# The text unit's scans ahead of the token mixing, and 18 of 48 drives on GpSimd

**Profile.** The page is one execution under the profiler, slowest core; times in us unless marked ns, Lnnn a source line. Parts: engine busy times, 40 slices in busy tenths (PEclk is TensorE's granted clock), DMA queues, the critical chain, the costliest instruction groups (busy, mean ns, idle before and its releaser), DMA issues. The chain is left out here.

```text
span 278.4 us, 3286 instructions; the slowest of 8 cores (270.7 to 278.4 us)
## 1 busy us (share of the span) xinstructions
PE 248.6 (89%) x1013; PEld 93.5 (34%) x1013; DVE 210.4 (76%) x285; ACT 149.0 (54%) x244; POOL 137.3 (49%) x98
## 2 busy tenths in 40 slices
PE   7699997988788999999999999999999998387791
PEld 3442232523223333433333334333323333033350
DVE  2251480388788998999999999999999999127483
ACT  1376204124974987569743894459433544235550
POOL 3301012049575758665866586666767767502001
PEclk9968998559959999999999999999999999859595
DMA  5993000000000000000000000000000000000002
GB/s 145 272 334 127 2 0 0 1 1 0 0 2 0 0 1 2 0 0 1 2 0 0 2 0 1 0 1 2 0 2 0 0 0 1 2 0 0 0 0 59
DMA packets 4840, 6.71 MB, mean 24 GB/s; under 512 B 2292, under 2 KB 2420, under 8 KB 4824
## 3 DMA queue, kind: packets, MB, share of 16 engines
q1 hardware_dynamic: 4000, 5.51, 6.7%
q10 hardware_dynamic: 824, 1.00, 1.2%
HBM read 6.11 MB, written 0.39 MB: 23 GB/s over the span
## 5 line engine op out<-in xcount | busy, mean ns | idle before, releaser
L451 ACT ACTIVATE psum<-psum,a_neg 128x512 f32<-128x512 f32 x96 | 60.3, 658 | 61.2 <-PE psum L573 59.8
L573 PE MATMUL psum<-delta,pick 32*128 32x512 f32 x192 | 78.6, 656 | 0.0
L320 POOL TENSOR_TENSOR front<-states,c_all 128x1024 f32<-128x1024 f32 x24 | 56.4, 2352 | 38.9 <-DVE states L977 22.6
L573 PE MATMUL psum<-du,pick 32*128 32x512 f32 x192 | 67.2, 664 | 4.2 <-DVE states L960 2.4
L320 POOL TENSOR_TENSOR front<-gamma,c_all 128x1024 f32<-128x1024 f32 x24 | 56.4, 2352 | 28.8 <-DVE gamma L977 28.8
L960 DVE TENSOR_TENSOR states<-psum,b_all 128x1024 f32<-128x1024 f32 x48 | 57.8, 1204 | 14.2 <-PE psum L573 12.7
L977 DVE TENSOR_TENSOR_SCAN states<-psum,states 128x512 f32<-128x512 f32 x48 | 57.8, 1246 | 2.6 <-ACT psum L451 2.6
L977 DVE TENSOR_TENSOR_SCAN gamma<-psum,gamma,states 128x512 f32<-128x512 f32 x32 | 39.2, 1265 | 0.5 <-ACT psum L451 0.5
L573 PEld LDWEIGHTS psum<-delta,pick 32*128 32x128 f32 x192 | 24.2, 188 | 33.5 <-issue 33.2
L573 PEld LDWEIGHTS psum<-du,pick 32*128 32x128 f32 x192 | 24.8, 192 | 19.4 <-issue 19.4
L573 PE MATMUL psum<-front,ssm_weights 128*32 128x512 f32 x192 | 27.5, 624 | 2.7 <-POOL front L320 2.7
(11 more groups left out here) (113 smaller groups left out, 254.4 us busy)
## 6 DMA issues: line engine op xcount, KB each, us to landing
gamma<-in_gamma_t SPq DMA_DIRECT2D x8, 512.0 KB, 14.4
ssm_weights<-in_pack_ssm ACTq DMA_DIRECT2D x1, 708.0 KB, 12.7
front<-in_first SPq DMA_DIRECT2D x1, 504.0 KB, 5.3
ffn_weights<-in_pack_ffn SPq DMA_DIRECT2D x1, 391.5 KB, 13.0
out<-x_rms SPq DMA_DIRECT2D x1, 256.0 KB, 2.7
mix_weights<-in_pack_mix ACTq DMA_DIRECT2D x1, 128.5 KB, 8.7
resid<-in_txt ACTq DMA_DIRECT2D x1, 128.0 KB, 7.4
out<-x_rms SPq DMA_DIRECT2D x1, 128.0 KB, 2.8
```

Of the source, the lines that this page charges most:

```text
L320: g_.tensor_tensor(y_part[:, J % 4, :, :], h[d][:, 2 * j:2 * j + 2, :], c_all[:, u % 2, :].rearrange("p (o t) -> p o t", o=1).to_broadcast ...
L451: a.activation(o[:, :], o[:, :], ACT.Exp, scale=a_neg[:, n:n + 1]).then_inc(decay_done, 1)
L573: return t_.matmul(o, lhsT, rhs, start=start, stop=stop, **kw)
```

**Old kernel.**

| | before |
|---|---|
| time, median of 3 runs | 281.37 us (280.03 to 281.81) |
| the profiled execution | 280.29 us, its slowest core's span 278.4 us |
| busy, share of the span: TensorE / VectorE / ScalarE / GpSimd | 89% / 76% / 54% / 49% |
| first scan starts, last scan starts | 55.9 us, 235.1 us |
| mean granted TensorE clock of that core | 0.902 |

**Task.**

```python
# mixing, 1024 tokens of width 64
q, k, v = x @ Wq + bq, x @ Wk + bk, x @ Wv + bv
y = ((d_gamma * (q @ k.T)) @ v) @ Wo + bo
h = concat([where(y >= 0, y, prelu_a * y), txt])           # 1536 x 64
# one direction of the state-space layer; u = rmsnorm(layernorm(h)); backward on the flipped rows
xh, z = split(u @ in_proj.T)                               # 128 channels each
xc = silu(causal_conv4(xh) + conv_b)
dt, Bm, Cm = split(xc @ x_proj.T)                          # 4, 16, 16
delta = softplus(dt @ dt_w.T + dt_b)
s = exp(delta * A) * s + delta * Bm * xc                   # step by step, 128 x 16 states
y = ((s . Cm) + xc * D) * silu(z) @ out_proj.T
# h += forward + backward; then a feed-forward on the tokens whose router weight is in the top half
```

**Change tried.** The text unit's weights get a pack of their own, loaded first; the text is laid out on the host so that each partition reads one piece. The text unit's scans begin after two of the eight score blocks; the other six run inside unit 0, at pairs 0 to 3, 6 and 7, with banks 4 and 5 (those of the spread delta*x) for the scores, and the output and side banks for the sums. For 18 of the 48 pairs the delta*x is no longer spread by TensorE: SyncE copies 8 rows of it to 128 partitions by an SBUF-to-SBUF transfer, and GpSimd multiplies by B. The bias of the mixing's output is added by a matmul with a row of ones, and two Relus on ScalarE and one operation on VectorE replace three on VectorE. The residual's coefficients are split from those of the norm, and the drives and C products get other buffers.

```diff
+DRIVES = [(2, 4, 5, 7), (3, 6), (2, 4, 7), (2, 4, 7), (2, 4, 7), (2, 4, 7)]
+KEEP = [(), (1, 4, 6), (1, 4, 6), (1, 4, 6), range(8), range(8)]
+POOL_DRIVES = [pair for u, js in enumerate(DRIVES) for pair in (PAIRS * u + j for j in js)]
+MIX_PAIRS = {0: 2, 1: 3, 2: 4, 3: 5, 6: 6, 7: 7}
+FRONT_MIXES = 2
...
+        def slot(J):
+
+            return u_extra if J % 4 == 3 else drive[:, J % 4, :, :]
...
+            for n, J in enumerate(POOL_DRIVES):
+                u, j = divmod(J, PAIRS)
+                at_least(sp, pool_drive, n - 1)
+                sp.wait_ge(du_done, u + 1)
+                at_least(sp, scanned, 2 * (J - 3))
...
+                for i in range(2):
+                    k = 2 * j + i
+                    rows = 32 * (k % NSTRIP) + 8 * (k // NSTRIP)
+                    sp.dma_start(slot(J)[:, i, :],
+                                 du[rows:rows + 8, u % 2, :].rearrange("m (o t) -> m o t", o=1).to_broadcast([8, NS, CH]))\
+                        .then_inc(u_in[n % 2], 16)
...
+            def pool_drive_pair(J):
+                u = J // PAIRS
+                n = by_pool(J)
+                pool.wait_ge(u_in[n % 2], 32 * (n // 2 + 1))
+                pool.wait_ge(b_copied, u + 1)
+                g_.tensor_tensor(slot(J), slot(J),
+                                 b_all[:, u % 2, :].rearrange("p (o t) -> p o t", o=1).to_broadcast([P, 2, CH]),
+                                 ALU.mult).then_inc(pool_drive, 1)
...
+                    if pair(u, j) + 4 in POOL_DRIVES:
+                        pool_drive_pair(pair(u, j) + 4)
...
+                if p < FRONT_MIXES:
+                    to = 2
+                else:
+                    to = DU_BANK
+                    J = next(k for k, q in MIX_PAIRS.items() if q == p)
+                    pe.wait_ge(drive_done, by_vector(min(J, 6) + 2))
...
             def spread_du(J, i):
                 u = J // PAIRS
+                if J in POOL_DRIVES:
+                    return
                 pe.wait_ge(du_done, u + 1)
-                at_least(pe, drive_done, J)
+                at_least(pe, drive_done, by_vector(J))
                 if J == 0:
-                    pe.wait_ge(ret_copied, 2)
+                    pe.wait_ge(pick_done, 1)
+                    pe.wait_ge(b_copied, 1)
+                if J - 2 in MIX_PAIRS and J - 2 <= max(MIX_PAIRS):
+                    pe.wait_ge(sc_mixed, MIX_PAIRS[J - 2] + 1)
                 spread(bank[DU_BANK + i], J, i, du[:, u % 2, :]).then_inc(du_mm, 1)
...
             for J in range(END):
                 u, j = divmod(J, PAIRS)
+                if J < 6:
+                    if J in MIX_PAIRS:
+                        score(MIX_PAIRS[J])
+                    if j in (3, 4, 5):
+                        keep_clock(J + 2)
+                    for i in range(2):
+                        spread_delta(J + 2, i)
+                    for i in range(2):
+                        spread_du(J + 2, i)
+                    if J in MIX_PAIRS:
+                        retain(MIX_PAIRS[J])
+                    if j == 0:
+                        queries(1)
+                    if j == 2:
+                        mixer_out(0)
+                    if j == 4:
+                        turn(0)
+                        conv_x(1)
+                    continue
...
                 u, j = divmod(J, PAIRS)
-                if J + 1 < END:
+                if J + 1 < END and J > 7:
                     products(J + 1)
-                scans(J)
+                scan(J, 0)
+                if J < 7:
+                    products(J + 1)
+                scan(J, 1)
+                if J in MIX_PAIRS:
+                    mix(MIX_PAIRS[J])
+                if J == 7:
+                    products(8)
+                if u == 0:
+                    if j == 3:
+                        prelus(0)
+                        norm(0)
```

More of the change, by code:

```diff
@@ L193, in build @@
         decay_done, drive_done = sem("decay_done"), sem("drive_done")
+        u_in = [sem(f"u_spread_in{k}") for k in range(2)]
+        pool_drive = sem("pool_drive_done")
         scanned, part_done, state_added = sem("scanned"), sem("c_product"), sem("state_added")
@@ L336, in _ @@
-                    if j == 3 and u + 1 < NU:
-                        delta_x(u + 1)
+                        for J in range(2, 4):
+                            if J in POOL_DRIVES:
+                                pool_drive_pair(J)
+                    if pair(u, j) + 4 in POOL_DRIVES:
+                        pool_drive_pair(pair(u, j) + 4)
             coefficients3(1)
@@ L505, in _ @@
                 for j in range(PAIRS):
-                    if u == 0 and j == 2:
-                        rms_rows(1)
                     if pair(u, j) + 2 < NU * PAIRS:
                         decays(pair(u, j) + 2)
-                    if u + 1 < NU:
-                        late = 1 if u == 0 else 0
-                        if j == late:
+                    if u == 0:
+                        if j == 0:
+                            queries(1)
+                        if j == 1:
+                            retained(0)
+                            relus(0)
+                        if j == 2:
+                            rms_rows(0)
+                        if j == 4:
+                            normed(0)
+                        if j == 5:
+                            session(1)
+                            softplus(1)
+                            b_copy(1)
+                        if j == 6:
+                            c_copy(1)
+                            z_copy(1)
+                        if j == 7:
+                            residual_rows(2)
+                    elif u == 1:
+                        if j == 0:
+                            retained(1)
+                            relus(1)
+                        if j == 1:
+                            rms_rows(1)
+                            normed(1)
+                        if j == 2:
+                            z_copy(2)
+                            session(2)
+                        if j == 3:
+                            softplus(2)
+                        if j == 4:
+                            b_copy(2)
+                            residual_rows(0)
+                        if j == 5:
+                            c_copy(2)
+                            residual_rows(1)
+                        if j == 7:
+                            z_copy(3)
+                    elif u + 1 < NU:
+                        if j == 0:
@@ L513, in _ @@
                             session(u + 1)
-                        if j == 1 + late:
+                        if j == 1:
                             softplus(u + 1)
-                        if j == 2 + late:
+                        if j == 2:
                             b_copy(u + 1)
-                        if j == 3 + late:
+                        if j == 3:
                             c_copy(u + 1)
-                    if u == 0 and j == 6:
-                        normed(1)
-                        residual_rows(2)
@@ L718, in _ @@
             pe.wait_ge(fills, 1)
-            for _ in range(3):
+            for _ in range(WARM):
                 mm(SIDE[:, :], y_gate[:, 0:P], y_gate[:, :])
@@ L722, in _, with keys, queries @@
             pe.wait_ge(fills, 2)
-            for i in range(2):
+            def keys(i):
                 mm(bank[2 + i][:, :], W["w_kk"], x_t[:, cols(i)]).then_inc(k_mm, 1)
-                mm(bank[i][:, :], W["w_qq"], x_t[:, cols(i)]).then_inc(q_mm, 1)
+            def queries(i):
+                at_least(pe, c_copied, i)
+                mm(Q_BANK[i][:, :], W["w_qq"], x_t[:, cols(i)]).then_inc(q_mm, 1)
+            prepare_delta()
+            keys(0)
+            queries(0)
+            pe.wait_ge(bw_in, 16)
+            turn(2)
+            keys(1)
+            pe.wait_ge(k_copied, 2)
+            pe.wait_ge(q_copied, 1)
+            conv_x(0)
+            score(0)
+            raw_delta(0)
             for s in range(NI):
@@ L802, in weight_columns, with sums @@
                 last.then_inc(wcol_mm, 1)
+            def sums(lo, up):
+                for k in range(lo, up):
+                    for i in range(2):
+                        add_state(k, i)
             END = NU * PAIRS
@@ L806, in _ @@
                 u, j = divmod(J, PAIRS)
+                if J < 6:
[3 more added lines that the diff above has]
+                        keep_clock(J + 2)
+                    for i in range(2):
+                        spread_delta(J + 2, i)
+                    for i in range(2):
+                        spread_du(J + 2, i)
+                    if J in MIX_PAIRS:
+                        retain(MIX_PAIRS[J])
+                    if j == 0:
+                        queries(1)
+                    if j == 2:
+                        mixer_out(0)
+                    if j == 4:
+                        turn(0)
+                        conv_x(1)
+                    continue
```

(148 more changed lines are left out.)

440 lines of the change are left out of this document (225 added, 215 removed).

**After the run.** Run time went up by 20.2%.

| | before | after |
|---|---|---|
| time, median | 280.7 us (4 runs, 278.52 to 281.81) | 338.0 us (4 runs, 335.32 to 340.72) |
| ratio, 95% interval | | 1.202 (1.189 to 1.216): slower |
| span of the profiled execution's slowest core | 278.4 us | 338.6 us |
| first scan | 55.9 us | 27.7 us |
| VectorE busy | 210.4 us (76%) | 194.8 us (58%) |

The profiled execution took 340.72 us, the slowest of the four, but both dies show the same clock and span, so its stages can be read.

What follows compares the result with a forecast made beforehand. VectorE set the scans before; GpSimd with its waits was to limit units 2 to 5 after. Start -28, unit 0 +7.5, unit 1 +1.5, units 2 to 5 -7: -26, so 281.4 becomes 255 us, range 246 to 267.

Steps and rivals of the forecast that it cites:

- The start (28 us gained): Text unit, before the mixing: a smaller pack loaded first brings the first scan from 55.92 to near 28 us.
- The transfers have several pairs of lead and should be hidden: Units 2 to 5: the transfers feeding GpSimd's drives were expected to cost no time; no duration was given.
- GpSimd becomes the limit of units 2 to 5, at 27.2 us a unit: Three drives a unit leave VectorE; GpSimd comes to 26.9 us, units fall from 29.0 to about 27.2, 7 us in four.
- Unit 0 about 42 us and unit 1 about 31: Six mixes inside unit 0 take it from 34.6 to about 42 us; the second half's ending adds 1.5 to unit 1.
- The strongest way to a slower kernel, half clock in units 0 and 1: Gaps in unit 0 halve TensorE's clock through unit 1: some 50 us more, about 305 us; slower given 0.03.
- The tail left as it was: Behind the last scan: a tail of some 42 us that the change leaves alone.

**Why the prediction was wrong.**

A time of 255 us, faster, was forecast. The kernel takes 338.0, 1.202 times the time before (1.189 to 1.216). The main cause is the SBUF-to-SBUF transfers that feed GpSimd's drives: with them left out, and the 18 multiplies still on GpSimd, the kernel took 277.5 us; with the same bytes copied from 16 leading rows in place of 8, it took 292.6.

- **The start (28 us gained): right.** The first scan came at 27.7 us, as forecast at 28.
- **"The transfers have several pairs of lead and should be hidden": this is the step that failed.** The transfers got no duration, and a lead in pairs was taken for enough. A pair's transfers take 12.5 us from issue to multiply, as they stayed on half of the DMA engines (busy share 0.42 of all 16) and each 2 KB packet took 0.31 us. The buffer is free only three pairs, 10.5 us, before the scan, and transfer and multiply need 14.9. On GpSimd there was hardly any lead: the multiply stands in its order right behind the product with C of the very pair whose scans free the buffer, and GpSimd waited 71.5 us for transfers in all. Behind the multiply stand the products with C that TensorE and through it the exponentials need. A unit took 37.7 us in place of the forecast 27.2. With the multiply put two pairs later in GpSimd's order the time fell from 338 to 309.3 us (one run), and then VectorE waited 40.0 us for the drives.
- **GpSimd becomes the limit of units 2 to 5, at 27.2 us a unit: near in size where there are no transfers, not shown in its mechanism.** Without transfers a unit took 28.0 us, on shorter multiplies (1.9 us in place of 2.35), with GpSimd busy for 25.0, VectorE for 25.4 and TensorE for 26.5 of them. In the changed kernel itself GpSimd was busy 103 of 151 us there.
- **Unit 0 about 42 us and unit 1 about 31: mis-sized.** They took 66.0 and 47.2; with the transfers left out 52.9 and 40.7, so some 20 of the 49 us lost here are the transfers' too. With the new order alone, and no drive on GpSimd, they took 60.1 and 45.6, and the kernel 294.4 us against 281.5 before. Of the 29.9 us by which the scans began earlier, only 4.4 were left when unit 1 began (86.1 us against 90.5). So the order alone would have missed the forecast too. Leaving out the six woven mixes did not help (294.0 us), nor did starting the preparation of unit 1 two pairs sooner in addition (291.0). Neither the mixes nor the place of the preparation alone sets it. The forecast priced the mixes by VectorE's time and gave their products on TensorE none. With the new order alone TensorE was busy for 49.7 of unit 0's 54.9 us even on a core that had the full clock, against 29.5 of 34.6 before. That this sets the unit is likely, but no experiment shows it.
- **The strongest way to a slower kernel, half clock in units 0 and 1, was not what happened.** The granted clock was 0.84 and 0.82 in them, and units 2 to 5 lost 34.6 us, where the forecast had a gain. Units 0 and 1 lost 49.1 us together, but with the new order alone unit 0 took 54.9 us at full clock and 60.1 at 0.89, so the clock is the small part of it.
- **The tail left as it was: mis-sized by 4.7 us.** It took 46.8 us against 42.1, at a granted clock of 0.68 against 0.72; why is open.

**What to carry to other kernels.**

An operation moved to an idle engine is priced by how its operand gets there. Write down the transfer's duration, the time for which its buffer is free ahead of the use, and how many transfers fall in a stage; here 14.9 us against 10.5, and three of 12.5 in a stage of 29. Ask also when the waiting engine comes to its wait: a lead counted in pairs is worth little if it gets there soon after the transfer starts. Look at the leading count of a transfer's access pattern: a pair's two transfers took 12.5 us as 8 rows copied 16 times and 7.0 as 16 rows copied 8 times. And an engine that works in order should wait for a transfer only when nothing that others need stands behind it.

**What the hardware showed.**

- Two transfers of 256 KB inside the SBUF took 12.5 us with 8 leading rows and 7.0 with 16, at 47 and 77 GB/s in the windows of one pair; the first loads of the kernel before ran at 307 GB/s and a share of 0.99 (from 10 to 20 us). The DMA engines' busy share stayed below a half over a whole transfer (0.42), and that was the sign. Even with 16 rows the rate was a quarter of the loads': a 2 KB packet took 0.31 us in these copies, with 8 rows and with 16, and 0.084 us in the loads.
- Work taken away from TensorE gave no time back: without six score and retain blocks the granted clock in unit 0 was 0.67 in place of 0.89, and the unit took 62.6 us in place of 60.1.
- In one execution of one kernel the cores had different granted clocks in the same unit: 55.6 us at 0.79 on one core, 64.6 us at 0.63 on another (the earlier preparation, without the mixes).
- A 128x1024 multiply on GpSimd took 2.35 us with two different operands and 1.9 us with the same broadcast row as both.
